# Routed experts in units of 128 tokens with the weights as the moving operand, expert weights split once by GpSimd during self attention, causal mask on VectorE

**Profile.** One profiled execution on the slowest core, in us unless ns is written; L12 is line 12 of the kernel. 1 busy time (PEld: TensorE's weight loads), 2 busy tenths in 40 slices (PEclk: granted clock), 3 DMA queues, 4 the chain that ended last, 5 costly groups with the idle time before them and its releaser, 6 DMA issues. The chain is left out here.

```text
span 2418.4 us, 40787 instructions
## 1 busy us (share of the span) xinstructions
PE 2303.9 (95%) x14070; PEld 2015.2 (83%) x14070; DVE 1530.5 (63%) x3134; ACT 997.8 (41%) x2224; POOL 721.9 (30%) x674
## 2 busy tenths in 40 slices
PE   6889999999999999999968899799999999999997
PEld 5678888888888888888856677699999999999996
DVE  5735555454546465554564767677777777777774
ACT  5623333333434333343341111255555555555553
POOL 1232020020111020200143133445454545454543
PEclk8889999999999999999989999899999999999999
DMA  3110000000000000000041001688888888888885
GB/s 131 53 44 27 9 23 11 9 17 17 17 17 17 9 26 9 17 17 9 0 162 65 1 13 47 204 240 246 238 249 236 250 234 253 230 252 234 250 237 111
DMA packets 61255, 255.76 MB, mean 106 GB/s; under 512 B 8096, under 2 KB 8096, under 8 KB 51616
## 3 DMA queue, kind: packets, MB, share of 16 engines
q1 hardware_dynamic: 31872, 187.09, 21.7%
q0 software_dynamic: 29056, 67.65, 14.5%
q10 hardware_dynamic: 288, 0.53, 0.1%
HBM read 207.52 MB, written 47.71 MB: 106 GB/s over the span
## 5 line engine op out<-in xcount | busy, mean ns | idle before, releaser
L672 DVE TENSOR_TENSOR space_lo<-ps,space_hi 128x512 fp32r<-128x512 f32 (+3 forms) x256 | 119.6, 488 | 209.5 <-ACT space_hi L627 209.5
L1348 POOL DMA_INDIRECT out<-y,sidx x130 | 209.6, 1612 | 48.6 <-issue 29.6
L54 PE MATMUL ps<-xT_0hi,space_hi 128*128 128x256 f32 (+1 forms) x768 | 215.3, 280 | 1.8 <-DVE xT_0lo L1501 1.8
L56 PE MATMUL ps<-xT_0hi,space_lo 128*128 128x256 f32 (+1 forms) x768 | 215.7, 281 | 0.0
L55 PE MATMUL ps<-xT_0lo,space_hi 128*128 128x256 f32 (+1 forms) x768 | 215.3, 280 | 0.0
L55 PE MATMUL ps<-xT_1lo,gu_1hi 128*128 128x256 f32 x744 | 209.4, 282 | 0.0
L54 PE MATMUL ps<-xT_1hi,gu_1hi 128*128 128x256 f32 x744 | 208.8, 281 | 0.0
L56 PE MATMUL ps<-xT_1hi,gu_1lo 128*128 128x256 f32 x744 | 208.3, 280 | 0.0
L649 DVE SCALAR_TENSOR_TENSOR HS<-ps,rinv,HS 128x512 f32<-128x512 f32 x260 | 180.0, 747 | 21.9 <-PE ps L56 21.9
L607 ACT ACTIVATE qkT_hi<-ps 128x512 fp32r<-128x512 f32 x128 | 76.8, 600 | 275.9 <-PE ps L56 275.9
L1343 POOL DMA_INDIRECT xg<-normed_rows,gidx x124 | 158.7, 1280 | 41.9 <-issue 41.9
(11 more groups left out here) (318 smaller groups left out, 7096.7 us busy)
## 6 DMA issues: line engine op xcount, KB each, us to landing
gu_raw<-in_wgu SPq DMA_DIRECT2D x62, 1408.0 KB
dn_raw<-in_wdn SPq DMA_DIRECT2D x63, 768.0 KB
xg<-in_wqk SPq DMA_DIRECT2D x17, 512.0 KB, 3.3
xg<-in_wv SPq DMA_DIRECT2D x9, 512.0 KB, 3.3
x<-in_x SPq DMA_DIRECT2D x4, 1024.0 KB, 5.6
x_spill<-x SPq DMA_DIRECT2D x4, 1024.0 KB, 3.9
xg<-in_wo SPq DMA_DIRECT2D x8, 512.0 KB, 3.2
x<-x_spill SPq DMA_DIRECT2D x4, 1024.0 KB, 6.7
```

The costliest lines, as they stand in the source:

```text
L54: nc.tensor.matmul(out, lhs[0], rhs[0], start=start, stop=False)
L56: return nc.tensor.matmul(out, lhs[1], rhs[0], start=False, stop=stop)
L672: nc.vector.tensor_tensor(pT[1][:, 0:i + 1, w], ps_t[k % 2][:, 0:(i + 1) * P].rearrange("p (j t) -> p j t", t=P), pT[0][:, 0:i + 1, w].bit ...
L1348: nc.gpsimd.indirect_dma_start(out, bass.IndirectOffsetOnAxis(ap=sidx[q][h][:], axis=0), y[q][:, h, :], None, bounds_check=T + BT - 1, oob ...
```

**Starting point.**

| | before |
|---|---|
| time, median of 3 | 2422.87 us (2418.66 to 2425.14) |
| the profiled execution's own time | 2420.15 us |
| its span | 2418.4 us |
| PE busy | 2303.9 us (95%) |
| DVE busy | 1530.5 us (63%) |
| ACT busy | 997.8 us (41%) |
| POOL busy | 721.9 us (30%) |
| bytes moved by DMA | 255.76 MB |
| granted TensorE clock, mean | 0.977 of full speed |

**Reference program.**

```python
x = x + xattn(layernorm(x), ctx)          # 4 x 512 tokens, width 512
y = layernorm(x)                          # then one transformer block on y:
h = rmsnorm(y, ln1_w)
q, k, v = h @ wq, h @ wk, h @ wv          # 16 heads of 128
scores = q k^T / sqrt(128), causal        # 512 x 512 for each head and batch
y = y + softmax(scores) v @ wo
t = rmsnorm(y, ln2_w)                     # 2048 tokens
probs = softmax(t @ gate_w.T)             # 16 experts
topv, topi = top_k(probs, 6)              # weights cw, normed to sum 1
hh = silu(t @ eg_w[e].T) * (t @ eu_w[e].T)        # 352 wide, for each chosen expert
routed = sum over e of cw[:, e] * (hh @ ed_w[e].T)
shared = silu(t @ sg_w.T) * (t @ su_w.T) @ sd_w.T # 704 wide, all tokens
out = x + y + routed + shared
```

**Change tried.**

- Routed experts: 112 units of 128 slots instead of 64 blocks of 256. The tokens are now the stationary operand and the weights move: 24 matmuls of 352 columns for gate and up, and 9 of 512 columns for the down projection. The product comes out with tokens on partitions, so it is transposed (3 transposes) before the down projection.
- Each expert's weights, high and low parts, are loaded once into a ring of three slots. TensorE reads from SBUF where its unit's expert lies (`base_of`, twice per unit) and its number (`expert_of`, for the wait), and addresses its moving operand by that register.
- The high and low parts of all expert weights are made by GpSimd during self attention: 160 chunks of 128 x 512 are loaded, split and stored to DRAM (20 for each pair of heads, between GpSimd's other jobs). The weights of v and of every second head's q and k share one buffer.
- The second norm and the shared expert load weights that are already split; ScalarE, VectorE and GpSimd split none there.
- The causal mask is added by VectorE to the diagonal 128 x 128 of each tile in PSUM before the maximum, instead of by a matmul.

```diff
+UNITS = ((T * TOPK + E * (P - 1)) // P + 1) // 2 * 2
-NBLOCKS = (T * TOPK + E * (BT - 1)) // BT // 2 * 2 + 2
...
 # self attention, GpSimd and SyncE
+CHUNKS_AFTER_LOAD = [range(0), range(0), range(0, 6), range(6, HP_CHUNKS)]
+CHUNKS_AFTER_JOB = [range(0), range(0, 6), range(6, 14), range(14, HP_CHUNKS)]
+def store_chunk(g, c):
+    k, turn = c % 2, HP_CHUNKS // 2 * g + c // 2
+    sp.wait_ge(chunk_low, ONE + HP_CHUNKS * g + c + 1)
+    columns = bass.ds(CH * (HP_CHUNKS * g + c), CH)
+    sp.dma_start(split_w[0][:, columns], chunk_hi[k][:].bitcast(F32)).then_inc(chunk_stored[k], 16)
+    sp.dma_start(split_w[1][:, columns], chunk_raw[k][:]).then_inc(chunk_stored[k], 16)
+    sp.wait_ge(chunk_stored[k], 32 * turn + 32)
+    load_chunk(k, bass.ds(HP_CHUNKS * g + c + 2, 1))
+def split_chunk(g, c):
+    k, turn = c % 2, HP_CHUNKS // 2 * g + c // 2
+    pool.wait_ge(ld_chunk[k], 16 * turn + 16)
+    nc.gpsimd.tensor_tensor(chunk_hi[k][:], chunk_raw[k][:], zero[:].to_broadcast([P, CH]), ALU.add).then_inc(chunk_high, 1)
+    pool.wait_ge(chunk_high, ONE + HP_CHUNKS * g + c + 1)
+    nc.gpsimd.tensor_tensor(chunk_raw[k][:].bitcast(F32R), chunk_raw[k][:], chunk_hi[k][:].bitcast(F32),
+                            ALU.subtract).then_inc(chunk_low, 1)
...
                     if job == 0:
-                        pool.wait_ge(pe_qk, ONE + 2 * STEPS * g)
+                        pool.wait_ge(pe_v, ONE + VG * g + VG)
                     elif job == 1:
                         pool.wait_ge(pe_w, ONE + ST * (STEPS * g + 1))
                     elif job == 2:
                         pool.wait_ge(pe_qk, ONE + 2 * STEPS * g + 2 * NB)
                     else:
-                        pool.wait_ge(pe_v, ONE + VG * g + VG)
+                        pool.wait_ge(pe_qk, ONE + 2 * STEPS * g + 2 * STEPS)
                     split(job % 2, [flat_qk[1], flat_o, flat_qk[0], flat_v][job], EARLY + JOBS * g + job)
+                    for c in CHUNKS_AFTER_JOB[job]:
+                        split_chunk(g, c)
...
 # self attention, TensorE
-                                [k[:, 1, 0:width[i]] for k in qkT], True, False)
-                        nc.tensor.matmul(ps_s[i][:, i * P:(i + 1) * P], ident16[:], causal[:],
-                                         start=False, stop=True).then_inc(pe_s, 1)
+                                [k[:, 1, 0:width[i]] for k in qkT], True, True).then_inc(pe_s, 1)
 # self attention, VectorE
                         dve.wait_ge(pe_s, ONE + ST * n + k + 1)
-                        nc.vector.tensor_reduce(negmax[:, s % 2, i:i + 1], ps_s[i][:, 0:(i + 1) * P], AX.X,
-                                                ALU.max, negate=True).then_inc(dve_max, 1)
+                        diagonal = ps_s[i][:, i * P:(i + 1) * P]
+                        nc.vector.tensor_tensor(diagonal, diagonal, causal[:], ALU.add).then_inc(dve_mask, 1)
+                        if k:
+                            largest(s, n, k - 1)
+                    largest(s, n, ST - 1)
...
 # routed experts, SyncE
+for e in range(1, E):
+    if e >= SLOTS:
+        done = sp.value_load(ends_of[0:1, e - SLOTS:e - SLOTS + 1], min_val=0, max_val=UNITS)
+        sp.wait_ge(pe_d, ONE + done)
+    sp.wait_ge(ld_ring, LOADED + 32 * (e - 1))
+    for half in range(2):
+        at = (e % SLOTS * 2 + half) * EW
+        sp.dma_start(ring[:, at:at + EW].bitcast(F32), split_w[half][:, (NSH + e) * EW:(NSH + e + 1) * EW]).then_inc(ld_ring, 16)
 # routed experts, TensorE
+def base(n):
+    return pe.value_load(base_of[0:1, bass.ds(n, 1)], min_val=0, max_val=(SLOTS - 1) * 2 * EW)
+def weights(at, columns, size):
+    return [ring[:, bass.ds(at + (half * EW + columns), size)] for half in range(2)]
+def down(n, q, weighed):
+    at = base(n)
+    if weighed:
+        pe.wait_ge(dve_y, ONE + n - 1)
+    pe.wait_ge(dve_h, ONE + n + 1)
+    for c in range(NI):
+        last = matmul3(nc, ps_d[q][:], [h[:, c, :] for h in hT], weights(at, GU + c * D, D), c == 0, c == NI - 1)
+    last.then_inc(pe_d, 1)
+def step(n, turn, q, before=2, more=True):
+    at = base(n)
+    expert = pe.value_load(expert_of[0:1, bass.ds(n, 1)], min_val=0, max_val=E - 1)
+    pe.wait_ge(ld_ring, 32 * expert + LOADED)
+    pe.wait_ge(dve_x, ONE + n + 1)
+    for m, (bank, done) in enumerate(((ps_g, pe_g), (ps_u, pe_u))):
+        for j in range(DC):
+            last = matmul3(nc, bank[:, 0:I], [x[:, j, :] for x in xT[q]], weights(at, (m * DC + j) * I, I),
+                           j == 0, j == DC - 1)
+        last.then_inc(done, 1)
+    if more:
+        transposed(turn + 1 + q, 1 - q)
+    if before:
+        down(n - 1, 1 - q, before > 1)
+    pe.wait_ge(dve_p, ONE + n + 1)
+    for c in range(NI):
+        last = nc.tensor.transpose(ps_h[:, c * P:(c + 1) * P], prod[:, c * P:(c + 1) * P], ident[:])
+    last.then_inc(pe_h, 1)
```

More of the change, by code:

```diff
@@ L39 @@
 IT = [(0, 128), (128, 128), (256, 96)]
-BT = 256
-NBLOCKS = (T * TOPK + E * (BT - 1)) // BT // 2 * 2 + 2
-SLOTS = NBLOCKS * BT
+UNITS = ((T * TOPK + E * (P - 1)) // P + 1) // 2 * 2
+GU, DN = 2 * DC * I, len(IT) * D
+EW = GU + DN
+WARM = EW + GU
+SLOTS = 3
+CH = 512
+HP_CHUNKS = 20
+CHUNKS = HP * HP_CHUNKS
+assert NE * EW <= CHUNKS * CH and HP_CHUNKS % 2 == 0
 LN_EPS = 1e-5
@@ L67, in counting, with placing, at, constants @@
     return counters, count
-def constants(nc, sem, ident, ident16, causal, neg_half, eps):
+def placing(nc, slab):
+    place = [slab]
+    def at(name, shape, dt=F32):
+        t = nc.alloc_sbuf_tensor_at(name, shape, dt, offset=place[0])
+        place[0] += 4 * math.prod(shape[1:])
+        return t
+    return at
+def constants(nc, sem, ident, causal, neg_half, eps):
     made = sem("const_made")
@@ L465, in self_attention @@
         dve_ri, pe_w, dve_acc = count("dve_ri"), count("pe_w"), count("dve_acc")
+        chunk_high, chunk_low = count("chunk_high"), count("chunk_low")
+        ld_chunk, chunk_stored = ([sem(f"{name}{k}") for k in range(2)] for name in ("ld_chunk", "chunk_stored"))
         JOBS, EARLY = 4, 1
-        flat_qk = [[w.rearrange("p a c n -> p (a c n)") for w in wqk_s[hh]] for hh in range(2)]
-        flat_v = [w[:].rearrange("p c n -> p (c n)") for w in wv_s]
+        CHUNKS_AFTER_LOAD = [range(0), range(0), range(0, 6), range(6, HP_CHUNKS)]
+        CHUNKS_AFTER_JOB = [range(0), range(0, 6), range(6, 14), range(14, HP_CHUNKS)]
+        flat_qk = [wqk_0, [w[:] for w in wv_or_qk]]
+        flat_v = flat_qk[1]
         flat_o = [w[:].rearrange("p a n -> p (a n)") for w in wo_s]
@@ L479, in load, with load_chunk @@
                 sp.dma_start(raw[r], src.rearrange("a p n -> p (a n)")).then_inc(ld_raw[r], 16)
+            def load_chunk(k, chunk):
+                sp.dma_start(chunk_raw[k][:], whole[chunk].rearrange("a p n -> p (a n)")).then_inc(ld_chunk[k], 16)
+            def store_chunk(g, c):
[6 more added lines that the diff above has]
+                load_chunk(k, bass.ds(HP_CHUNKS * g + c + 2, 1))
+            for k in range(2):
+                load_chunk(k, slice(k, k + 1))
             with sp.Fori(0, HP) as g:
@@ L485, in _ @@
                     load(job % 2, src)
+                    for c in CHUNKS_AFTER_LOAD[job]:
+                        store_chunk(g, c)
+            for k in range(2):
+                sp.wait_ge(ld_chunk[k], 16 * (CHUNKS // 2 + 1))
         @block.gpsimd
@@ L937, in _, with load_down, load_ring @@
         def _(sp):
[L938 to L950, removed]
+            def load_down(k):
+                for half in range(2):
+                    sp.dma_start(wdn_s[half][:].rearrange("p c n -> p (c n)").bitcast(F32),
+                                 split_w[half][:, k * EW + GU:(k + 1) * EW]).then_inc(ld_dn, 16)
+            def load_ring(half, columns):
+                first = NSH * EW
+                sp.dma_start(ring[:, half * EW + columns.start:half * EW + columns.stop].bitcast(F32),
+                             split_w[half][:, first + columns.start:first + columns.stop]).then_inc(ld_ring, 16)
+            load_down(0)
+            for half in range(2):
+                sp.dma_start(wgu_1[half][:].bitcast(F32), split_w[half][:, EW:EW + GU]).then_inc(ld_gu, 16)
+            sp.wait_ge(pe_u, NI * NBLK)
+            load_ring(0, slice(0, EW))
+            load_ring(1, slice(0, GU))
+            sp.wait_ge(pe_d, ST * NBLK)
+            load_down(1)
             for b in range(NB - 1):
@@ L1003, in _ @@
             for q, (buf, landed) in enumerate(zip(first_rows, ld_rows)):
-                for h in range(BT // P):
-                    at = 4 + q * (BT // P) + h
-                    nc.gpsimd.indirect_dma_start(buf[:, h, :], None, rows, bass.IndirectOffsetOnAxis(ap=token_of[:, at:at + 1], axis=0),
-                                                 bounds_check=T + BT - 1, oob_is_err=True).then_inc(landed, 16)
+                nc.gpsimd.indirect_dma_start(buf[:, 0, :], None, rows, bass.IndirectOffsetOnAxis(ap=token_of[:, q:q + 1], axis=0),
```

(180 more changed lines are left out.)

404 lines of the change are left out of this document (125 added, 279 removed).

**Predicted.** The prediction took TensorE to bound the routed stage, its matmuls following without a gap. Its terms summed as 2423 - 115 + 45 - 10 + 5 = 2348 us; it forecast 2345 us, range 2265 to 2450 us.

**After the run.** Change in run time: -2.8%.

The changed kernel takes 2355.24 us (median; 2352.17 to 2358.11) against 2422.75 us before: a ratio of 0.9723, with a 95% interval of 0.9704 to 0.9742, so 67.5 us less. The profiled execution after the change spans 2355.1 us, 63.3 us less than the 2418.4 us before.

The account below looks back on a forecast made before the run.

Parts of the forecast that it names:

- TensorE's time for a unit, 6.7 us, from the spacing of its matmuls before the change: Routed stage: a 128-slot unit takes 3.90 + 2.12 + 0.70 = 6.7 us; 112 units about 753 us, 115 us less.
- Register loads and run-time addresses, 0.4 us per unit, 45 us in all: Routed stage, TensorE's queue: three register loads per unit and run-time addresses, partly hidden behind queued matmuls, add 45 us.
- The path to a slower kernel: all three register loads paid in full, 2.5 us per unit: Routed stage: 3 x 0.84 us on 112 units costs 282 us instead of 45; about 2585 us; chance of slower 0.16.
- SyncE's bound of 0.84 us: Between two SyncE issues, one register load and its address arithmetic take at most 0.84 us; nearest price for TensorE's loads.
- The mask in self attention, 10 us gained: Self attention: the mask's matmul goes, a VectorE addition precedes each maximum; only 10 us counted as gained.
- a margin of 0.92 us: Self attention: last exponential ends 812.72 us, TensorE needs it at 813.64 us; four additions of about 0.3 us use this up.
- GpSimd's splitting beside its jobs, 5 us lost: GpSimd's split of the expert weights fits beside its jobs with little slack; 5 us lost.
- the two terms of self attention: The mask's move to VectorE, 10 us gained, and GpSimd's split of expert weights, 5 us lost.

**Why the prediction was right, and where its terms were off.**

The forecast was 2345 us (range 2265 to 2450 us; its terms add up to 2348 us); 2355.2 us was measured. The main cause of the gain is that the routed stage computes fewer padded slots, 14336 instead of 16384, while TensorE, which bounds it, spends no less on a slot: the stage went from 861.9 us to 805.7 us, and with 128 units, the same 16384 slots as before, it took 922.5 us and the kernel 2467.6 us in a single run, slower than before. The second cause is the causal mask, moved from TensorE to VectorE: with it put back alone the kernel took 2377.2 us, and a step of self attention 13.74 us instead of 13.43 us.

- *TensorE's time for a unit, 6.7 us, from the spacing of its matmuls before the change.* Right: with TensorE's register loads taken away and the weights' loads cut to 64 columns every unit took 6.66 to 6.72 us. The spacing of matmuls in a dense stretch carried over to another number of columns and to the other operand moving.
- *Register loads and run-time addresses, 0.4 us per unit, 45 us in all.* The 45 us came out near by luck: from the first product to the last the stage takes 790.0 us, and 741.9 us with the register loads gone and the weights' loads cut, 48 us. That the register loads alone make it up was wrong. In a quiet stretch, where no weights are loaded, they and the run-time addresses cost 0.56 us per unit (7.25 us against 6.69 us), and with the weights' loads cut they cost 60 us in the stage (802.2 us against 741.9 us); but taking them away alone gave back 2 us, because units that run faster then wait for rows. Beside two loads of 2.2 MB for the next expert, a gather of rows landed 12.5 us after its issue, where 3.4 us was the median with the weights' loads cut; TensorE waited 4.2 us for it and then ran at a granted clock of 0.50, which is 1.2 GHz, for some microseconds. The forecast did not see this second bound: none of its terms is a wait for rows. The stage loads each expert's weights once now, but in bursts at up to 406 GB/s, with scatters and gathers behind them. The Trainium skill, "DMA: Bandwidth & Descriptors", section "Issuing engines are not separate DMA queues", says that DMAs of every issuing engine run on the same 16 engines and interleave; the trace agrees: a scatter that lands in 4.7 us as a rule took up to 14.1 us.
- *The path to a slower kernel: all three register loads paid in full, 2.5 us per unit.* It did not come: the three cost 0.56 us together. SyncE's bound of 0.84 us for one load with its address arithmetic was far too wide as a price of a load among queued matmuls: on TensorE the load itself lasted 0.30 us as a rule and 1.00 us at most, and TensorE still had matmuls to do in part of that time. By the Trainium skill, "Advanced Engine Details and Errata", sections "Sequencer Loop" and "Engine Queue Depths", the sequencer goes on while engine instructions wait in a queue of 64 entries on TensorE, from which one would expect the loads to be hidden altogether; the traces do not bear that out in quiet stretches, where the starts of the product's transposes and of the next unit's first matmul are 0.78 us apart, and 0.25 us without the loads.
- *The mask in self attention, 10 us gained.* Too small: 20 us. The forecast weighed four additions against a margin of 0.92 us and took most of the gain away. The additions (0.29 us each) did use the margin up, to 0.05 us, but TensorE loses little there: the two starts around it are 0.29 and 0.34 us apart where both were 0.23 us, which is 0.17 us in a step, while the scores take 1.93 us instead of 2.33 us without the mask's four matmuls. A step went from 13.76 us to 13.42 us.
- *GpSimd's splitting beside its jobs, 5 us lost.* It fitted in all steps, which kept their length, but the term was mis-sized, because the end of the stage was not looked at: six chunks follow the last job of the last pair of heads, with no attention left to hide them. The next stage started 13.7 us after self attention's last addition. With two chunks there instead of six it started 13.5 us earlier, at 1207.2 us instead of 1220.7 us.

So the two terms of self attention missed by 10 and 8 us in opposite directions, and the sum held for that reason too. The largest miss is in the routed stage as a whole: 56.2 us were gained, where 70 us were forecast. Of these 14 us, 6 us are that the 64 blocks before took 861.9 us and not 868 us (every second block lasted 13.47 us, and the forecast took 13.57 us for all), and 8 us that the 112 units took 805.7 us and not 798 us.

What stays open: the register loads' gap is 0.5 us in every unit of a quiet stretch but nothing or 0.3 us in the units after a burst. The traces show with what that goes: a register load that began 2.0 to 2.9 us after GpSimd began to issue a scatter lasted up to 1.0 us, others 0.30 us as a rule, and the bursts move the scatters. Why a scatter should hold such a load up is not shown, and no run moved the scatters alone. Nor did any run compute the smaller blocks in the old form, with the weights stationary; so it is not shown that the moving weights were needed for the gain.

**What to carry to other kernels.**

Where TensorE is dense, count the columns and the padded work first: smaller blocks paid here through 12.5% fewer slots, and not through operands, loads or splits that TensorE did not wait for. Before taking one wait away, ask what ends last next: here two bounds hid each other, and neither alone was worth a thing. When work is put into the shadow of a stage, look at the stage's last turn: what follows the last job there has nothing to hide behind.

**What the runs showed of the hardware that was not expected.**

- The kernel got slower by 12 us when most bytes of its weight loads were taken away (2367.7 us against 2355.2 us), since nearly all units then took the 7.25 us of the quiet stretch, and not the 6.67 to 7.0 us that follow a burst. Of the 112 loads of an expert's number into a register of TensorE, 94 then lasted over 0.35 us, and 32 with the whole loads.
- How long a register load of TensorE lasts hangs on when it falls: with the small loads, the 101 that began 2.0 to 2.9 us after GpSimd began to issue a scatter lasted 0.46 to 1.01 us, the other 227 had a median of 0.30 us.
- A wait of TensorE for rows costs more than itself. With the register loads gone, one wait of 4.17 us lay in two units of 9.85 and 10.50 us instead of 6.67 us, 7.0 us lost: in the 5 us after it the granted clock was 0.50, and matmuls of 512 columns started 0.43 us apart instead of 0.23 us.
